# An 8-core graph layer kernel: a weight chunk loaded ahead of adj, the bias row spread by TensorE, and the first statistics made from sums

### What does this kernel compute?

```python
def layer0(x, adj, bias):
    W = adj * adj
    return einsum('bnf,nm->bmf', x, W) + bias

def layer1(h, mask, W_lang, W_grav, W_V, W_O, gate, log_sigma):
    z_l, z_g, v = h @ W_lang.T, h @ W_grav.T, h @ W_V.T
    zn  = z_l / max(norm(z_l), EPS)
    A_l = max(zn @ zn.T, 0) * not_eye
    d2  = max(sq + sq.T - 2 * z_g @ z_g.T, 0)          # sq = sum(z_g * z_g)
    A_g = exp(-d2 / (2 * sigma * sigma)) * not_eye
    K   = w * row_norm(A_l * mask) + (1 - w) * row_norm(A_g * mask)
    return (K @ v) @ W_O.T

x = layernorm(x + layer0(x, adj, bias))
x = layernorm(x + layer1(x, adj, ...))
```

### What was edited?

The second chunk of the two weights is issued before adj. The bias is no longer broadcast from memory to 128 partitions by SyncE's queue: ScalarE's queue loads one row, TensorE multiplies it with a row of ones into a PSUM bank, and ScalarE copies the bank to `bias_b`. For the first pair, the addition of the bias also accumulates the row sums, VectorE scales them to the negated mean, ScalarE squares the centred tile with an accumulated sum, and GpSimd makes the factors from that; the second pair keeps `bn_stats` and `bn_aggr`. The order of ScalarE's and VectorE's work after the first mix changes a little.

```diff
@@ -243,11 +254,10 @@
                 sp.dma_start(wo_raw[:, v], w_o_c[:, v]).then_inc(wvo_loaded[v], 16)
 
             load_wvo(0)
+            load_wvo(1)
             sp.dma_start(mask[:], adj.rearrange("(j p) m -> p j m", p=P)).then_inc(adj_loaded, 16)
-            load_wvo(1)
             for t in range(T):
                 sp.dma_start(x_raw[:, t], x_pairs[0][:, t]).then_inc(x0_loaded[t], 16)
-            sp.dma_start(bias_b[:], bias.broadcast_to([P, D])).then_inc(bias_loaded, 16)
             for v in range(2, C):
                 load_wvo(v)
             for b in range(PAIR):
...
@@ -296,6 +306,20 @@
                 pool.wait_ge(made["rstd_made"], done + 1)
                 nc.gpsimd.tensor_tensor(b["nmr"][:, ns], b["nmean"][:, ns], b["rstd"][:, ns], ALU.mult).then_inc(made["nmr_made"], 1)
 
+            def first_factors(b):
+
+                ns = tiles_of(b)
+                pool.wait_ge(first_squared, J * b + J)
+                nc.gpsimd.tensor_scalar(first["veps"][:, ns], first["squares"][:, ns], 1.0 / D, LN_EPS, ALU.mult,
+                                        ALU.add).then_inc(first_veps_made, 1)
+                pool.wait_ge(first_veps_made, b + 1)
+                nc.gpsimd.tensor_tensor(first["rstd"][:, ns], first["veps"][:, ns], minus_half[:, 0:J],
+                                        ALU.pow).then_inc(first_rstd_made, 1)
+                pool.wait_ge(first_rstd_made, b + 1)
+                pool.wait_ge(first_nmean_made, J * b + J)
+                nc.gpsimd.tensor_tensor(first["nmr"][:, ns], first["nmean"][:, ns], first["rstd"][:, ns],
+                                        ALU.mult).then_inc(first_nmr_made, 1)
+
             def lang_norms(k):
                 pool.wait_ge(r_guarded, k + 1)
                 if k:
...
@@ -328,8 +352,8 @@
             pool.wait_ge(ident_made, 1)
             nc.gpsimd.affine_select(out=ident[:], in_=ident[:], compare_op=ALU.not_equal, fill=1.0, base=0,
                                     pattern=[[0, J], [-1, P]], channel_multiplier=1).then_inc(ident_made, 1)
-            norm_factors(0, 0, 0, 2)
-            norm_factors(0, 1, 2, T)
+            for b in range(PAIR):
+                first_factors(b)
             x1_lo(3)
             for c in (2, 3):
                 pool.wait_ge(wl_hi[c], 1)
...
@@ -344,7 +368,7 @@
             pool.wait_ge(mix_made, 1)
             nc.gpsimd.affine_select(out=mask[:], in_=mask[:], compare_op=ALU.not_equal, fill=0.0, base=0,
                                     pattern=[[P, J], [-1, N]], channel_multiplier=1).then_inc(mask_made, 1)
-            norm_factors(0, 2, T, 2 * T)
+            norm_factors(0, 0, 0, T)
             lang_norms(0)
             mask_spread_rows()
             lang_norms(1)
...
@@ -365,9 +389,19 @@
 
             def normalize(which, done, k, t, dst, src):
                 act.wait_ge(lns[which]["nmr_made"], done)
-                b, n = ln[which], k * T + t
+                b, n = ln[which], which * k * T + t
                 return nc.scalar.activation(dst[:, t], src[:, t], ACT.Identity, bias=b["nmr"][:, n:n + 1],
                                             scale=b["rstd"][:, n:n + 1])
+
+            def first_square(t):
+                act.wait_ge(first_nmean_made, t + 1)
+                nc.scalar.activation(h[0][:, t], mixed[:, t], ACT.Square, bias=first["nmean"][:, t:t + 1],
+                                     accum_out=first["squares"][:, t:t + 1]).then_inc(first_squared, 1)
+
+            def first_normalize(t):
+                act.wait_ge(first_nmr_made, t // J + 1)
+                nc.scalar.activation(h[0][:, t], mixed[:, t], ACT.Identity, bias=first["nmr"][:, t:t + 1],
+                                     scale=first["rstd"][:, t:t + 1]).then_inc(h0_ready[t], 1)
 
             def x1_hi_of(t):
                 act.wait_ge(x1_loaded[t // J], 16)
...
@@ -438,15 +472,20 @@
                 hi(v_s[0][:, T - 1, HALVES[q]], bank[LAST_VAL[q]][:, HALVES[q]]).then_inc(v_hi, 1)
 
 
+            act.dma_start(bias_row, bias).then_inc(bias_loaded, 16)
+            act.wait_ge(bias_ready, 1)
+            nc.scalar.copy(bias_b[:], bank[BIAS][:]).then_inc(bias_out, 1)
             for t in range(T):
                 act.wait_ge(x0_loaded[t], 16)
                 hi(x_s[0][:, t], x_raw[:, t]).then_inc(x0_hi, 1)
+            for t in range(T):
+                first_square(t)
+            first_normalize(0)
             act.wait_ge(mix_ready, T)
-            normalize(0, 1, 0, 0, h[0], mixed).then_inc(h0_ready[0], 1)
             x1_hi_of(0)
+            first_normalize(2)
             x1_hi_of(1)
             x1_hi_of(2)
-            normalize(0, 2, 0, 2, h[0], mixed).then_inc(h0_ready[2], 1)
             x1_hi_of(3)
             for c in range(C):
                 save_wvo(c)
...
@@ -467,7 +506,7 @@
             for c in range(C):
                 act.wait_ge(wl_split[c], 1)
             for t in range(T):
-                normalize(0, 3, 1, t, h[1], mixed).then_inc(h1_ready, 1)
+                normalize(0, 1, 1, t, h[1], mixed).then_inc(h1_ready, 1)
             for e in range(C):
                 z_hi(0, e, zg_t, ZG, zg_ready, zg_hi)
             lang_out(0)
...
@@ -524,33 +563,39 @@
 
 
             def tile_stats(which, k, t, src, summed):
-                n = k * T + t
-                dve.wait_ge(summed, n + 1)
+                n = which * k * T + t
+                dve.wait_ge(summed, k * T + t + 1)
                 nc.vector.bn_stats(ln[which]["stats"][:, n, :], src[:, t]).then_inc(lns[which]["stats_made"], 1)
 
             def tile_mean(which, k, t):
-                n = k * T + t
+                n = which * k * T + t
                 dve.wait_ge(lns[which]["stats_made"], n + 1)
                 nc.vector.bn_aggr(ln[which]["mv"][:, n, :], ln[which]["stats"][:, n, :]).then_inc(lns[which]["mean_made"], 1)
 
-            def mix_sum(k, t):
-                dve.wait_ge(mix_ready, k * T + t + 1)
-                if k:
+            def first_mix_sum(t):
+                dve.wait_ge(mix_ready, t + 1)
+                nc.vector.scalar_tensor_tensor(mixed[:, t], bank[MIX[0][t]][:], 1.0, bias_b[:], ALU.mult, ALU.add,
+                                               accum_out=first["total"][:, t:t + 1]).then_inc(mix_out, 1)
+
+            def first_mean(t):
+                dve.wait_ge(mix_out, t + 1)
+                nc.vector.tensor_scalar(first["nmean"][:, t:t + 1], first["total"][:, t:t + 1], -1.0 / D, None,
+                                        ALU.mult).then_inc(first_nmean_made, 1)
+
+            def mix_outs(b):
+                for t in (J * b, J * b + 1):
+                    dve.wait_ge(mix_ready, T + t + 1)
                     dve.wait_ge(h0_ready[t], 1)
-                nc.vector.tensor_tensor(mixed[:, t], bank[MIX[k][t]][:], bias_b[:], ALU.add).then_inc(mix_out, 1)
-
-            def mix_outs(k, b):
+                    nc.vector.tensor_tensor(mixed[:, t], bank[MIX[1][t]][:], bias_b[:], ALU.add).then_inc(mix_out, 1)
                 for t in (J * b, J * b + 1):
-                    mix_sum(k, t)
+                    tile_stats(0, 1, t, mixed, mix_out)
                 for t in (J * b, J * b + 1):
-                    tile_stats(0, k, t, mixed, mix_out)
-                for t in (J * b, J * b + 1):
-                    tile_mean(0, k, t)
-
-            def h0_of(t, done):
-                dve.wait_ge(lns[0]["rstd_made"], done)
-                nc.vector.tensor_scalar(h[0][:, t], mixed[:, t], ln[0]["mv"][:, t, 0:1], ln[0]["rstd"][:, t:t + 1],
-                                        ALU.subtract, ALU.mult).then_inc(h0_ready[t], 1)
+                    tile_mean(0, 1, t)
+
+            def h0_of(t):
+                dve.wait_ge(first_rstd_made, t // J + 1)
+                nc.vector.tensor_scalar(h[0][:, t], mixed[:, t], first["nmean"][:, t:t + 1], first["rstd"][:, t:t + 1],
+                                        ALU.add, ALU.mult).then_inc(h0_ready[t], 1)
 
             def x1_lo(t):
                 dve.wait_ge(x1_hi, t + 1)
...
@@ -706,13 +751,14 @@
             nc.vector.reduce_sum(mix_lo_sum[:], bank[LO_SUM][:, 0:J], axis=AX_X).then_inc(mix_lo_known, 1)
             for t in range(T):
                 x0_lo(t)
-            dve.wait_ge(bias_loaded, 16)
-            mix_outs(0, 0)
-            mix_outs(0, 1)
-            h0_of(1, 1)
+            dve.wait_ge(bias_out, 1)
+            for t in range(T):
+                first_mix_sum(t)
+                first_mean(t)
+            h0_of(1)
             x1_lo(0)
+            h0_of(3)
             x1_lo(1)
-            h0_of(3, 2)
             x1_lo(2)
             wl_hi_of(0)
             wl_hi_of(1)
...
@@ -722,8 +768,8 @@
             wl_hi_of(3)
             for c in range(C):
                 ht_lo(0, c)
-            mix_outs(1, 0)
-            mix_outs(1, 1)
+            for b in range(PAIR):
+                mix_outs(b)
 
             dve.wait_ge(gates_exp, 2)
```

(20 more changed lines are left out.)

### Where does the old version spend its time?

The page is one execution under the profiler, slowest core; times in us unless marked ns, Lnnn a source line. Parts: engine busy times, 40 slices in busy tenths (PEclk is TensorE's granted clock), DMA queues, the critical chain, the costliest instruction groups (busy, mean ns, idle before and its releaser), DMA issues.

```text
span 132.9 us, 1688 instructions; the slowest of 8 cores (131.7 to 132.9 us)
## 1 busy us (share of the span) xinstructions
PE 124.2 (93%) x588; PEld 100.0 (75%) x588; DVE 85.2 (64%) x228; ACT 55.6 (42%) x99; POOL 33.9 (26%) x55
## 2 busy tenths in 40 slices
PE   6879999999999999999999999999999999999910
PEld 6524754788888888888898888888888888889900
DVE  0085697999994052674545385237567899989680
ACT  3007008999112922362163421334435444538700
POOL 2000044369997000040072000000004430035330
PEclk9999999999999999999999999999999999999996
DMA  4999999810000000000300000000000000000584
GB/s 114 189 294 270 340 242 311 260 37 0 2 0 0 0 5 0 0 1 2 72 7 5 0 0 0 0 0 0 0 0 2 5 2 0 0 0 0 189 280 168
DMA packets 5465, 9.29 MB, mean 70 GB/s; under 512 B 848, under 2 KB 1104, under 8 KB 5456
## 3 DMA queue, kind: packets, MB, share of 16 engines
q1 hardware_dynamic: 5456, 9.18, 23.7%
HBM read 7.08 MB, written 2.10 MB: 69 GB/s over the span
## 4 chain that ended last, share of the span: by engine, by line
PE 88%; DMA 5%; DVE 2%; SPq 1%; POOLq 0%; POOL 0%; issue 0%
PE bank L843 55%; PE bank L856 8%; PE bank L916 6%; PE bank L862 6%; DMA aff<-w_o_t 5%; PE bank L917 4%; PE bank L939 4%; PE bank L909 2%; PE bank L896 1%; PE bank L890 1%; DVE last_stats L677 1%; SPq L242 1%; DVE mixed L672 1%; POOLq L43 0%; POOL last_rstd L357 0%; DVE mixed L833 0%
## 5 line engine op out<-in xcount | busy, mean ns | idle before, releaser
L856 PE MATMUL bank<-aff,y 128*128 128x512 f32 x32 | 14.7, 601 | 1.5 <-DMA aff<-w_o_t 1.5
L523 DVE SCALAR_TENSOR_TENSOR zg_t<-zg_t,bank 128x512 fp32r<-128x512 f32 x8 | 5.4, 686 | 14.8 <-ACT zg_t L388 14.8
L303 POOL TENSOR_TENSOR r_l<-guarded,minus_half 128x4 f32<-128x4 f32 x2 | 2.0, 1018 | 43.3 <-DVE guarded L605 43.3
L856 PEld LDWEIGHTS bank<-aff,y 128*128 128x128 f32 x32 | 5.8, 190 | 8.4 <-issue 5.7
L520 DVE TENSOR_TENSOR v_lo<-bank,v_hi 128x512 fp32r<-128x512 f32 (+1 forms) x9 | 5.7, 629 | 8.0 <-ACT v_hi L364 8.0
L388 ACT ACTIVATE zl_t<-bank 128x512 fp32r<-128x512 f32 x8 | 4.8, 596 | 13.2 <-PE bank L843 13.2
L364 ACT ACTIVATE v_hi<-bank 128x512 fp32r<-128x512 f32 (+1 forms) x9 | 4.9, 547 | 11.8 <-PE bank L843 11.7
L292 POOL TENSOR_SCALAR ln_veps<-ln_mv 128x2 f32<-128x2 f32 (+2 forms) x6 | 1.6, 275 | 29.7 <-DVE ln_mv L534 29.5
L388 ACT ACTIVATE zg_t<-bank 128x512 fp32r<-128x512 f32 x8 | 4.6, 592 | 10.9 <-PE bank L843 10.9
L523 DVE SCALAR_TENSOR_TENSOR zl_t<-zl_t,bank 128x512 fp32r<-128x512 f32 x8 | 5.3, 684 | 5.0 <-ACT zl_t L388 4.9
L369 ACT ACTIVATE h<-mixed,ln_nmr,ln_rstd 128x512 f32<-128x512 f32 x6 | 4.5, 805 | 8.8 <-POOL ln_nmr L297 8.8
(11 more groups left out here) (157 smaller groups left out, 356.1 us busy)
## 6 DMA issues: line engine op xcount, KB each, us to landing
y<-w_v SPq DMA_DIRECT2D x4, 256.0 KB, 6.4
aff<-w_o_t SPq DMA_DIRECT2D x4, 256.0 KB, 8.2
x_raw<-x SPq DMA_DIRECT2D x4, 256.0 KB, 7.4
h<-w_lang_t SPq DMA_DIRECT2D x2, 512.0 KB, 13.7
x_raw<-w_grav_t SPq DMA_DIRECT2D x2, 512.0 KB, 12.7
out<-y SPq DMA_DIRECT2D x1, 1024.0 KB, 5.1
out<-mixed SPq DMA_DIRECT2D x4, 256.0 KB, 3.6
k_nm<-x SPq DMA_DIRECT2D x1, 512.0 KB, 11.9
```

The lines of the kernel that those rows point to most:

```text
L523: return nc.vector.scalar_tensor_tensor(dst, hi_part.bitcast(F32), -2.0, double, ALU.mult, ALU.add)
L856: last = nc.tensor.matmul(bank[WVO[c]][:], wv_raw[:, v, P * c:P * c + P], wo_raw[:, v], start=(v == 0), stop=(v == C - 1))
```

### How fast was the old version?

| | before |
|---|---|
| time, median of 3 runs | 135.71 us (135.0 to 136.17) |
| the profiled execution's own time | 134.66 us |
| its span on the slowest core (core 0) | 132.9 us |
| spans of the 8 cores | 131.7 to 132.9 us |
| granted TensorE clock, share of full, by core | 0.985 to 0.997 |
| PE busy | 124.2 us, 93% of the span |
| DVE busy | 85.2 us, 64% |
| ACT busy | 55.6 us, 42% |
| POOL busy | 33.9 us, 26% |
| chain that ended last | PE 88%, DMA 5%, DVE 2% |

### Did it help?

Slower: a run takes 1.4% more time than it did.

| | before | after |
|---|---|---|
| time, median of 4 | 135.75 us (135.0 to 136.17) | 137.39 us (136.68, 137.12, 137.66 and 154.91) |
| ratio after / before | | 1.0137, 95% interval 1.0079 to 1.0196 |
| the profiled execution's own time | 134.66 us | 137.12 us |
| spans of the 8 cores | 131.7 to 132.9 us | 134.5 to 135.3 us |
| PE busy | 124.2 us | 125.5 us |

By these medians the kernel became 1.64 us slower; the interval of the ratio leaves room for a loss under 1% and for one of nearly 2%. In the profiled execution every core's span grew.

A forecast was written before the change was run, and what follows sets the result against it. TensorE was taken to set the pace; late adj moves the sum product from 11.45 to 12.4 us, shifting all behind it about 0.9 us, perhaps 0.8 us over the cores: 136.5 us, range 134.9 to 137.7 us.

The forecast's parts named there:

- TensorE sets the pace, so only the start of its stretch without a gap can move the end: First 24 us: TensorE runs without a gap from 9.62 us, so only what comes before can move the end.
- The new statistics gain nothing: First pair: h0 comes earlier, but was already written at 23.88 us, before TensorE came at 24.09 us; no gain.
- adj lands late and takes the slack: Before the sum product: adj lands at 9.2 us, VectorE takes 3.07 us, 1.26 us of slack; start 12.4 us.
- the 0.9 us of the sum: Sum product at 9.2 + 3.07 + 0.1 = 12.4 us in place of 11.45 us; all that follows shifts about 0.9 us.
- The bias product hides in the wait before chunk 0, 0 to 0.3 us of delay, absorbed: TensorE's wait before 5.08 us takes the bias product; 0 to 0.3 us of delay, absorbed by the wait below.
- TensorE's wait of 0.84 us for chunk 1 goes away: Between chunk 0 and chunk 1 on TensorE: issuing chunk 1 ahead of adj removes the 0.84 us wait.

### Why was the prediction right in its direction and range, and too small?

The prediction was 136.5 us in a range of 134.9 to 137.7 us; the kernel took 137.39 us. By the ratio that is 1.4% more than before (0.8 to 2.0%), and a loss of over 1% had been given a chance of 0.22 against 0.66 for a change within 1%. The forecast had one cause and the runs show two; that the time fell inside the range all the same owes something to the range's width.

**The main cause.** TensorE sets the pace from the small sum product in chunk 1 to the end: from its start to the end of the span every core took 120.9 to 121.6 us before and 121.0 to 121.8 us after. That product started at 13.5 us in place of 11.1 us (medians over the cores), which moves the median span of a core from 132.2 to 134.5 us. The time goes by the slowest core, and that moved less, from 133.4 us (median of the ten executions of the kernel before at full clock that were taken beside the runs) to 135.3 us (of three). Two parts of the change hold the product back side by side, and each alone makes the kernel slower: with adj back ahead of chunk 1 but the one-row bias product kept, the kernel took 137.69 us (ratio 1.0154) and the sum product started at 13.4 us; with the bias loaded by DMA but chunk 1 kept ahead of adj, the kernel took 137.55 to 138.75 us (ratio 1.0189) with the sum product at 12.7 us and a median span of 133.85 us, and one core in the profile lost a further 1.5 us to a fall of its clock; with both put back and only the new statistics left, the ratio was 1.000. As they run side by side, their costs do not add: the later of the two decides, core by core, and the median comes to 13.5 us.

**TensorE sets the pace, so only the start of its stretch without a gap can move the end: right.** In the changed kernel the chain from the mix on has the pieces of before, 2.1 us later on the slowest core.

**The new statistics gain nothing: right.** The last tile of the first normalized pair, h0, was ready 2.1 us ahead of TensorE after the change, 0.2 us before it, and the run with the statistics alone took the time of before.

**adj lands late and takes the slack: right in mechanism, sized too low.** The prediction had adj at 9.2 us and the sum product at 12.4 us. adj landed at 9.5 to 10.4 us in the changed kernel (8.9 to 9.9 us with the bias by DMA), the five VectorE operations took 3.06 us as before, and the maximum was ready at 12.6 to 13.4 us. The position in the queue was judged by core 0 alone, and taken a little earlier than the 9.6 us at which its wait for chunk 1 had ended; on five cores before that wait ended at 9.0 to 9.95 us, and adj came 0.3 to 1.2 us later than assumed. Core 0 was also among the late ones before: its sum product started at 11.45 us, where the median is 11.1 us, so the shift was 2.4 us in place of the 0.9 us of the sum.

**The bias product hides in the wait before chunk 0, 0 to 0.3 us of delay, absorbed: this step failed.** The product started at 4.39 us on every core, right behind the warm-up, and delayed chunk 0 from 4.2 to 5.1 us to 5.7 us on two cores and 6.4 us on six. And it did more: with one of 128 rows in use, TensorE stayed at half pace (weight loads of 0.34 us in place of 0.19 us) up to 9.1 to 10.8 us on those six cores. There TensorE came to the sum product up to 0.9 us after the maximum was ready, and with an early adj it would still have come at 13.4 us. With adj back and 128 rows in the same place all eight cores were at full pace by 6.8 us; with the one-row product behind chunk 0 all sixteen cores of two executions were by 7.4 us. The product is not the only way to a late pace: with both parts put back, four of eight cores, whose chunk 0 landed 0.7 to 0.8 us behind the end of the warm-up, came to it at 8.8 to 10.4 us. How few rows are too few, no run tells. The Trainium skill, in TensorE: Matmul & The Clock Gate, section "What's actually happening", says that the array is gated to half clock until it has been active for some time, and that the moment of release shifts from run to run with the same instructions; the cores of one execution, with adj back and one row, bear that out with 5.6 us on one and 12.3 us on another. The section puts the shift at half a microsecond either way; the 6.7 us measured here are far more, and the measurement decides. The same page, in "Step-by-step: what each phase is for", says that the number of rows does not matter for how long a weight load takes; the trace agrees, with 0.29 us for the two loads of one row and 0.30 us for two loads of 128 rows at full pace (the product behind chunk 0, and chunk 1 behind it). So the rows changed nothing in how long the loads last and much in what followed. From the start of the product to that of chunk 0 it was 2.0 us with one row and 1.7 us with 128, on cores at half pace throughout.

**TensorE's wait of 0.84 us for chunk 1 goes away: right, but it was worth nothing.** On core 6 of the changed kernel no wait for a chunk is recorded; the 2.31 us for the maximum stand in its place.

What stays open: how much of the kernel's time the moved product or the one with 128 rows would give back with adj in its old place, as neither has a time of all cores at full clock; the spans of single cores say 1.4 to 1.5 us of 2.3 us for the moved one and 2.0 us for the 128 rows.

### What carries over to other kernels?

A product placed in an idle gap of TensorE ahead of its full pace can cost much more than its own length: here it held back chunk 0 and, with one row, the full pace too, up to 10.8 us. Read the length of the weight loads core by core before putting work there, and don't fill the start-up with a product that uses one row. When loads share one queue, moving one ahead puts the other back: adj, of 256 KB, landed at 5.3 to 7.5 us before and at 9.5 to 10.4 us behind the further 512 KB. The slack of the one that steps back (here 0.6 to 2.8 us from the maximum to the sum product) has to be read on every core against that. And two delays that end at the same wait have to be taken back together: taking back either one alone left the kernel at 137.55 us and more.

### What did the runs show of the hardware?

- The time at which TensorE reaches full pace differs by up to 6.8 us among the cores of one execution that run the same instructions (5.6 to 12.4 us with adj back and the one-row product kept), and the spans of the cores follow the start of the sum product nearly one to one (3.1 us of span for 3.26 us).
- The granted clock in the windows read 1.00 from 4 to 10 us on core 0 of the changed kernel, while the weight loads lasted 0.34 us. In the first 10 us the length of the loads tells the pace, the column does not. Windows of that core:

```profile
4.00:10.00 6.00, 6.00 (x10) 2.21 (x9) 0.28 (x1) 0.59 (x1) 0.00 (x0) 1.00 0.98 231
```

  Later they agree: with the bias by DMA core 1 had loads of 0.33 us from 14.7 us on, where the column reads 0.62 and 0.53.
- With the bias by DMA, a stand of 2.6 us in front of the sum product was followed on core 1 by a fall of the clock to its lower level for some 3.4 of the 4 us from 14 to 18 us, which cost about 1.5 us more than the stand itself (135.8 against 134.2 us, with sum products 0.14 us apart). Five other cores stood 2.0 to 2.7 us and had no such fall.
- A one-row product over 512 columns in fp32 is no shorter than one over 128 rows: 1.05 us at full pace from its start to that of the next product, where the products of chunks 2 and 3 take 0.86 us each (6.87 us for eight).
